# Routing: the multiplication of the turned weights by the norm's factor, on ScalarE in sixteen pieces

## What was changed

VectorE's `dve_wnt`, one multiplication of 128 x 512 per half, is gone. ScalarE has `act_wnt`: for each half, eight multiplications of 128 x 64, each by a factor that is one number per partition, sixteen in a turn. It waits for the same turned weights and the same pooling as before, and for the factors. In ScalarE's list half 0 stands between the copy of the pooled result and `act_lg`, and half 1 between `act_lg` and `act_exp`. The semaphore `wnt_ready` counts two a turn as before.

```diff
--- before.py
+++ after.py
@@ -1387,13 +1387,6 @@
                 nc.vector.scalar_tensor_tensor(wt[:], wt[:], GONE, ex[:], ALU.is_equal, ALU.mult
                                                ).then_inc(wt_ready, 1)
 
-            def dve_wnt(dve, j, h):
-                dve.wait_ge(t3_done, 2 * j + 1 + h)
-                if h == 0 and j:
-                    dve.wait_ge(pool_done, j)
-                nc.vector.tensor_tensor(wn_t[:, 4 * h:4 * h + 4, :].rearrange("t k (q e) -> t k q e", q=2),
-                                        by_batch(ps_v[:]), factor(j, h), ALU.mult).then_inc(wnt_ready, 1)
-
             @block.vector
             def _(dve):
                 dve.wait_ge(loaded, 64)
@@ -1405,12 +1398,8 @@
                         dve_scale(dve, it - 1)
                     if it < NP:
                         dve_var(dve, 2 * it)
-                    if it >= 2:
-                        dve_wnt(dve, it - 2, 0)
                     if it < NP:
                         dve_var(dve, 2 * it + 1)
-                    if it >= 2:
-                        dve_wnt(dve, it - 2, 1)
                     if 1 <= it <= NP:
                         dve_top(dve, it - 1)
                         dve_weights(dve, it - 1)
@@ -1459,6 +1448,18 @@
                 act.wait_ge(centred, j + 1)
                 nc.scalar.copy(pooled[:, :, 2 * j:2 * j + 2].rearrange("c e b -> c b e"),
                                ps_w[:, 2 * E:4 * E].rearrange("c (b e) -> c b e", e=E)).then_inc(pooled_read, 1)
+
+            def act_wnt(act, j, h):
+                act.wait_ge(t3_done, 2 * j + 1 + h)
+                act.wait_ge(rs_ready, 2 * j + 2)
+                if h == 0 and j:
+                    act.wait_ge(pool_done, j)
+                for i in range(4):
+                    for q in range(2):
+                        at = i * 2 * E + q * E
+                        last = nc.scalar.mul(wn_t[:, 4 * h + i, q * E:(q + 1) * E], ps_v[:, at:at + E],
+                                             rs[j % 3][:, 4 * h + i, q:q + 1])
+                last.then_inc(wnt_ready, 1)
 
             @block.scalar
             def _(act):
@@ -1469,8 +1470,13 @@
                             act_raw(act, 2 * it + q)
                     if it >= 3:
                         act_pooled(act, it - 3)
+                    if 2 <= it < NP + 2:
+                        act_wnt(act, it - 2, 0)
                     if 1 <= it <= NP:
                         act_lg(act, it - 1)
+                    if 2 <= it < NP + 2:
+                        act_wnt(act, it - 2, 1)
+                    if 1 <= it <= NP:
                         act_exp(act, it - 1)
                         act_weights(act, it - 1)
                     if 2 <= it < NP + 2:
```

## What the kernel has to compute

```python
t = t + _L1_attn_ref(_ln_t(t), ...)
t = t + _L1_ffn_ref(_ln_t(t), gate_w, gate_b, weight1, weight2)

def _L1_ffn_ref(x, gate_w, gate_b, weight1, weight2):      # x: 32 images, 1024 tokens, 128 channels
    logits = jnp.einsum('bsd,ed->bse', x, gate_w) + gate_b
    probs = jax.nn.softmax(logits, axis=1)
    vals, idx = jax.lax.top_k(probs.transpose(0, 2, 1), K) # 8 tokens of each expert and image
    ...
    pooled = jnp.einsum('bked,bke->bed', gathered, topv)
    ...                                                    # two matmuls of each expert, gelu between
    return outputs.at[jnp.arange(Bn)[:, None], flat_idx].add(weighted)
```

## Where the time went without the edit

| What | Before |
|---|---|
| Device time, median of three runs | 2946.9 us |
| Device time of the profiled execution | 2954.35 us |
| Span of the profiled execution | 2952.5 us |
| PE busy | 2759.5 us (93%) |
| PE weight load busy | 2504.6 us (85%) |
| DVE busy | 1760.2 us (60%) |
| ACT busy | 2032.8 us (69%) |
| POOL busy | 799.0 us (27%) |
| DVE multiplications by the factor (L1394) | 32, 688 ns each at the median, first at 2536.4 us, last at 2720.5 us |

### Its profile

One profiled execution on the slowest core, in us unless ns is written; L12 is line 12 of the kernel. 1 busy time (PEld: TensorE's weight loads), 2 busy tenths in 40 slices (PEclk: granted clock), 3 DMA queues, 4 the chain that ended last, 5 costly groups with the idle time before them and its releaser, 6 DMA issues. The chain is left out here.

```text
span 2952.5 us, 152479 instructions
## 1 busy us (share of the span) xinstructions
PE 2759.5 (93%) x64289; PEld 2504.6 (85%) x64289; DVE 1760.2 (60%) x9991; ACT 2032.8 (69%) x6705; POOL 799.0 (27%) x1364
## 2 busy tenths in 40 slices
PE   1999999999999999999999999997999999898675
PEld 0999999999999999999999999995888888788332
DVE  7455555555555555555555555557777787886115
ACT  6777777777777777777777777775788877444000
POOL 3222222222222222222222222222112221332341
PEclk9999999999999999999999999998999999998667
DMA  7000000000000000000000000001111110111777
GB/s 272 4 5 5 5 5 5 5 5 5 5 5 5 5 5 5 5 4 5 5 5 5 5 5 5 5 5 46 37 37 37 37 37 11 44 44 44 265 228 308
DMA packets 62605, 115.77 MB, mean 39 GB/s; under 512 B 23744, under 2 KB 28544, under 8 KB 61792
## 3 DMA queue, kind: packets, MB, share of 16 engines
q1 hardware_dynamic: 52864, 90.18, 8.8%
q0 software_dynamic: 6400, 9.45, 0.9%
q10 hardware_dynamic: 2656, 6.40, 0.6%
HBM read 79.24 MB, written 25.30 MB: 35 GB/s over the span
## 5 line engine op out<-in xcount | busy, mean ns | idle before, releaser
L502 DVE CUSTOM_DVE_ANT_1 h_parts<-ps_ta,h_parts 128x64 f16<-128x64 f32 x1024 | 229.4, 224 | 655.7 <-ACT ps_ta L422 654.2
L420 ACT ACTIVATE h_parts<-ps_ha,z_undo 128x64 f16<-128x64 f32 x1024 | 318.6, 311 | 317.5 <-PE ps_ha L342 280.9
L342 PE MATMUL ps_ha<-h_parts,w_hi 128*128 128x32 f16 x8192 | 519.5, 177 | 0.1
L342 PE MATMUL ps_hb<-h_parts,w_lo 128*128 128x32 f16 x8192 | 514.8, 176 | 0.0
L342 PE MATMUL ps_ha<-h_parts,w_lo 128*128 128x32 f16 x8192 | 514.7, 176 | 0.0
L342 PE MATMUL ps_hb<-h_parts,w_hi 128*128 128x32 f16 x8192 | 514.6, 176 | 0.0
L342 PEld LDWEIGHTS ps_ha<-h_parts,w_hi 128*128 128x128 f16 x8192 | 394.8, 96 | 62.4 <-issue 52.3
L342 PE MATMUL ps_ha<-h_parts,w_hi_s 128*128 128x32 f16 x8192 | 368.7, 176 | 0.0
L342 PE MATMUL ps_hb<-h_parts,w_hi_s 128*128 128x32 f16 x8192 | 359.6, 176 | 0.0
L342 PEld LDWEIGHTS ps_ha<-h_parts,w_lo 128*128 128x128 f16 x8192 | 349.4, 96 | 0.0
L342 PEld LDWEIGHTS ps_hb<-h_parts,w_hi 128*128 128x128 f16 x8192 | 349.4, 96 | 0.0
(11 more groups left out here) (281 smaller groups left out, 7903.7 us busy)
## 6 DMA issues: line engine op xcount, KB each, us to landing
w<-in_w SPq DMA_DIRECT2D x32, 1024.0 KB, 7.8
r_b<-s_ln SPq DMA_DIRECT2D x32, 512.0 KB, 3.6
out_y<-x_sb SPq DMA_DIRECT2D x32, 512.0 KB, 14.8
x_sb<-in_x SPq DMA_DIRECT2D x7, 2048.0 KB, 24.2
s_wn<-wn POOLq DMA_DIRECT2D x16, 512.0 KB, 3.0
sm<-rows SPq DMA_DIRECT2D x384, 1.0 KB, 2.1
wn_c<-s_wn ACTq DMA_DIRECT2D x11, 512.0 KB, 8.9
wn_c<-s_wn SPq DMA_DIRECT2D x5, 512.0 KB, 8.9
```

The costliest lines, as they stand in the source:

```text
L342: ins = nc.tensor.matmul(ps_h[half][i][:, p, m % 2, s // 2, :], w[:, k, m * 128:(m + 1) * 128], hx[q][:, k, r, :], start=False, stop=last, ...
L420: nc.scalar.activation(h_hi[p][:, 2 * half:2 * half + 2, s, :], z, ACT.Tanh, scale=z_undo[:, 0:1]).then_inc(hi_ready[half], 1)
L502: nc.vector.tensor_tensor_reduce(h_lo[p][:, 2 * half:2 * half + 2, s, :], h[half][:], h_hi[p][:, 2 * half:2 * half + 2, s, :], H_SCALE, -3 ...
```

## Expected

It took each routing turn to be set by when half 0 of the product is done, with PE running without a gap after it. Sum: 2946.9 + 0 (full turns) + 2 (last turns) = about 2949 us, range 2942 to 2958.

## On the chip

Change in run time: +0.29%.

| What | Before | After |
|---|---|---|
| Device time, median (nine runs of each, before's three among them) | 2946.72 us | 2953.25 us |
| Ratio after to before, 95% interval | | 1.0029 (1.0018 to 1.0040) |
| Device time of the profiled execution | 2954.35 us | 2956.05 us |
| Span of the profiled execution | 2952.5 us | 2954.2 us |
| DVE busy, whole span | 1760.2 us | 1742.8 us |

The kernel is slower by 0.29%, which is 8.5 us by the ratio and 6.5 us by the medians. The two profiled executions differ by 1.7 us only, because the one of before (2954.35 us) lies above that kernel's nine timed runs (2941.82 to 2950.65 us); it spent 6.8 us more behind the routing. The routing itself is where the change acts, and there the traces differ by 7.0 us.

A forecast was written before the change was run, and what follows sets the result against it.

The forecast's parts named there:

- a full turn: Routing loop: PE runs without a gap once half 0 is done, so a turn stays within 0.1 us of 12.53.
- a kernel slower by over 0.2%: Whole kernel: chance 0.23; strongest way was pieces near 0.28 us apart, half 0 0.55 us later a turn, about 2958 us.
- the term for the end of the routing: Last turns of the routing: nothing hides the product, two halves at 1.7 instead of 0.69 us add 2 us.
- Two small terms of the step: Each routing turn: half 0 ends 0.08 us later on ACT; earlier weights and unblocked raw copies give about -0.07 us.
- The price of a piece: Half 0 on ACT: eight 128x64 pieces 0.20 us apart, the last about 0.3 us, 1.7 us in all.

## Review

### Why the prediction was right on a full turn and short at the end

It forecast 2949 us, no difference beyond 0.2%, in a range of 2942 to 2958 us. The measured median, 2953.25 us, lies in the range, but the kernel is slower by 0.29% (0.18% to 0.40%), and a kernel slower by over 0.2% had been given less than one chance in four. What it said of a full turn held; the term for the end of the routing was too small by a factor of three, and the range was wide enough to hold that.

**The main cause.** In the two draining turns (the last two with a product, in which TensorE has no new tokens to transpose) TensorE can go on only when a half of the product is done, and a half now takes ScalarE 1.8 us where it took VectorE 0.7. The longer waits also brought a lower granted clock of TensorE forward, from the middle of a pooling to the wait in front of it. Together this costs 6.3 us from the last full pooling to the end of the routing, out of 7.0 us in all. With VectorE put back for the last two turns alone the kernel took 2947.5 us against 2946.5 for the kernel before (ratio 0.9993, 0.9980 to 1.0005); with ScalarE in the last two turns alone it took 2959.5 us (1.0033, 1.0018 to 1.0049), and the routing took 6.6 us more than before.

**The full turn: right.** The step was that a turn is set by the moment half 0 of the product is done, because TensorE runs on without a gap after it, and that ScalarE would have it at nearly the same moment. TensorE waited 0.96 us for it, against 0.97 us before, and a turn lasted 12.51 us instead of 12.53. The 1.37 us that VectorE no longer works in a turn shortened nothing. Two small terms of the step missed and cancelled. Half 0 was forecast 0.08 us later, and came 0.01 us later by the copy in front of it: ScalarE began it 0.18 and not 0.30 us after the start of the copy of the pooled result, and took 1.75 and not 1.70 us. The raw copies were forecast 0.07 us earlier, and gained 0.01: they start 0.65 us after TensorE's token transposition instead of 0.66. When ScalarE's order was changed so that half 0 came 1.6 us later, with no other work added, a turn at a granted clock of 1.00 went to 14.1 us.

**The price of a piece: right.** Eight pieces were put at 7 x 0.20 + 0.3 = 1.7 us, by the spacing of equal pieces in the recurrent stage. They took 1.75 us, with 1.81 us behind the biased logits. The Trainium skill, "ScalarE: Activation LUTs", section "What ACT_TABLE_LOAD costs", gives an activation with one pointer operand 280 ns + 0.833 ns for each element and an overlap of 93 ns from one to the next; an estimate from that page is 7 x 0.24 + 0.33 = 2.0 us for eight. The trace has 1.75 us, and the measurement decides.

**The end: the term that was mis-sized.** It was put at 2 us: two halves at 1.7 instead of 0.69 us. The pipeline is three turns deep, so there are two turns without new tokens, not one, and four halves. The measured parts:

| From the start of the last full pooling to the last pooled copy | us |
|---|---|
| Product of four halves, to TensorE's next start (1.05 + 1.13 + 1.06 + 1.06) | +4.3 |
| Half 1 behind the biased logits on ScalarE in the first draining turn (0.92 against 0.70) | +0.2 |
| First draining pooling, from its start to that of the centring matmul behind it, 7.44 against 5.37 | +2.1 |
| From the last full pooling to the centring matmul behind it, as ScalarE's weights come earlier (4.09 against 4.38) | -0.3 |
| Sum | +6.3 |

The pooling's line, +2.1 us, was not in the forecast at all. The granted clock was 1.00 when TensorE began to wait 2.13 us for half 1, and 0.50 (1.2 GHz) when its pooling began; 32 products took 7.09 us instead of 4.87, and 3.74 us in a full turn. With TensorE's waits of that turn filled by spare transpositions the pooling took 3.79 us and the routing 3.8 us less than the changed kernel's. The Trainium skill, "TensorE: Matmul & The Clock Gate", Part 1, says that the throttled clock is the default and that activity releases it; the trace agrees, as with more work on TensorE that pooling took 3.79 instead of 7.09 us.

**A smaller miss.** The first turn that has a product grew from 12.52 to 13.50 us. TensorE was slower there in both kernels (its 8 token transpositions took 1.97 us, not 1.04), so VectorE had had half 0 done without TensorE waiting; behind ScalarE it waited 0.94 us. The remaining full turns gave back 0.02 us each. That makes the other 0.7 of the 7.0 us.

**Not settled.** How much of the 6.3 us is the clock's belongs to this pair of traces: with VectorE doing the last two turns, the clock fell in the middle of the first draining pooling in the trace of the kernel before (4.87 us) and behind it in that of the kernel with VectorE put back (3.79 us). What follows the routing took between 211.5 and 222.9 us in seven traces, in no order that goes with the length of the routing. The ratio of the times (0.29%, 8.5 us) and the routing of the traces (7.0 us) agree within the interval of 5.3 to 11.8 us; whether the experts add or take a microsecond or two cannot be told from these runs.

### What to carry to other kernels

Moving work from a busy engine to an idle one gains nothing where a turn is set by when one result is done and not by an engine's sum; ask when the result comes, and on which engine it would come soonest. Then look at the turns where the pipeline fills and drains: there the latency of the slower engine was paid in full here, once for each half. And price a longer wait of TensorE by the clock it may lose, not by its length alone.

### What the runs showed of the hardware

A wait of TensorE can cost several times its length. With ScalarE's order changed so that TensorE waited 2.56 us instead of 0.96 us in each turn, the granted clock fell to 0.50 in 8 of 13 turns, while TensorE was at work behind the wait, and stayed at 1.00 in the other 5 behind the same wait; turns at 1.00 lasted 14.1 us and the others 20.2 us or more, and the kernel took 96 us more than the kernel before. With 2.02 us of spare transpositions put into the wait of every full turn the clock stayed at 1.00, and 32 of the 96 us were left. Small activations come dense on ScalarE: a 128x64 piece lasts 0.36 us at the median, but eight back to back take 1.75 us, so the seven after the first start 0.20 us apart ((1.75 - 0.36) / 7).
